# Feed-forward of an adaLN block on one core: a loop of 14 tiles per turn in place of 2

## The chip, the cores and the metric

The kernel runs on one core of one Trainium2 chip. The metric is the device time of one launch in microseconds (us). The core's engines take instructions from streams of their own: PE (matmul; its weight loads are shown as PEld), DVE (vector), ACT (scalar), POOL (GpSimd) and SP, which starts most of the DMAs. They meet at semaphores alone. What an engine's sequencer does by itself, such as register arithmetic, waits on a register's value and branches, is shown in the profile under the engine's name with a q behind it (DVEq, ACTq, PEldq) and isn't counted as busy.

## The reference

The block is one adaLN layer on x of shape (4, 2048, 256): attention with a learned bias, then a feed-forward part whose operands are rounded to FP4 in blocks of 16. The change touches the second part alone:

```python
def fp4_quant_dequant(x):
    xb = x.reshape(shape[:-1] + (shape[-1] // BLOCK, BLOCK))
    scale = jnp.max(jnp.abs(xb), axis=-1, keepdims=True) / 6.0
    scale = jnp.maximum(scale, jnp.float32(1e-12))
    xn = xb / scale
    idx = jnp.searchsorted(_MID, jnp.abs(xn))
    q = _GRID[idx] * jnp.sign(xn) * scale
    return q.reshape(shape)

gate = fp4_linear(x, w_gate)          # 256 -> 704
y = fp4_linear(x, w_up)               # 256 -> 704
h = jax.nn.silu(gate) * y
return fp4_linear(h, w_down)          # 704 -> 256

x = x + ga * attention(...)
h = _layernorm(x, axis=-1) * (1 + cb) + sb
x = x + gb * ffn(h, w_gate, w_up, w_down)
```

## The kernel before

The kernel first makes the modulation rows and the quantised weights, then the q, k and v projections, then the attention (written out in full, about 3.8 ms), and last the feed-forward, which takes the stretch from about 4190 us to the end.

The feed-forward works on T = 64 tiles of 128 tokens. One tile passes through four engines. ACT normalises it (`normalise`, L1195, into `h0`). DVE applies the modulation (`h1`, L1238, then `src[:, 0:D]`, L1245). DVE quantises the 960 columns of `src` in one pass of nine steps (L1254 to L1273): 256 columns are the input of one tile, and 704 are the hidden values of an earlier tile, so one pass serves both quantisations. PE transposes the result `qd` (`p_t`, L1291), ACT copies it to SBUF (`qT`, L1208 and L1209), PE multiplies the first 256 columns by the gate and up weights (`p_gu`, L1299), ACT takes the silu of the gate half (`gs`, L1212) and DVE multiplies it by the up half into `src[:, D:]` (L1242). PE multiplies the other 704 columns by the down weights (`p_dn`, L1308), DVE adds the residual (`residual`, L1231) and SP stores the tile (L1323).

`turn(t, u, has)` holds what one engine does for one t; u is the parity of t and picks one of two buffers, and has(k) tells whether tile t + k exists. Each engine issues its turns in the order of t, and every wait is a semaphore compared with a number made from t. Each step of the quantisation waits for the step before it, by `s_step`.

`tiles(eng, body)` (L1178) sets this order for DVE, ACT and PE alike: t from -3 to 1 is written out, then a loop `Fori(1, T // 2 - 2)` runs 29 turns of two tiles each, t = 2 to 59, and t = 60 to 63 is written out again. Inside the loop t is made from a register, so that waits and addresses need register instructions; where t is written out they are constants. At the end of each turn each of the three engines adds to its loop register, compares and branches back. SP has a loop of its own (L1320), which isn't touched.

Of the kernel before, what the change touches and what calls it, by code (L numbers as in the profile page):

```python
# [20 lines left out]
def adaln_block_kernel(nc, x_in, w_in, offs, amps, sharp, w_gate, w_up, w_down, c_in, wmod, out):  # L21
# [9 lines left out]
    T = B * NT  # L31
# [26 lines left out]
    with ctx:  # L58
# [1049 lines left out]
        with ExitStack() as st:  # L1108
# [4 lines left out]
            LAG = 3  # L1113
            MAGIC = 1.5 * 2.0 ** 22
            QOPS = 9
            wguT = sb("wguT", [P, FC, FW], fp32)
            wdT = sb("wdT", [P, FT, D], fp32)
            wdg = sb("wdg", [P, B, FT, D], fp32)
# [59 lines left out]
            def tiles(eng, body):  # L1178


                for t in range(-LAG, 2):
                    body(t, t % 2, lambda k, t=t: 0 <= t + k < T)
                with eng.Fori(1, T // 2 - 2) as t2:
                    for u in range(2):
                        body(t2 * 2 + u, u, lambda k: True)
                for t in range(T - 4, T):
                    body(t, t % 2, lambda k, t=t: 0 <= t + k < T)

            with nc.Block() as block:
                @block.scalar  # L1190
                def _(act):
                    def normalise(t, u):

                        act.wait_ge(s_mod, free2(t))
                        nc.scalar.activation(h0[:, u, :], row(X[:, bass.ds(t, 1), :]), ACT.Identity,  # L1195
                                             bias=nmr[:, bass.ds(t, 1)], scale=rstd[:, bass.ds(t, 1)]).then_inc(s_h0, 1)

                    def turn(t, u, has):
                        n = t + LAG

                        if has(4):
                            normalise(t + 4, u)
                        act.wait_ge(s_t, n + 1)
                        if has(1):
                            act.wait_ge(s_gu, ready(t + 1))
                        if not (isinstance(t, int) and t < 2):
                            act.wait_ge(s_dn, ready(t - 2))
                        nc.scalar.copy(qT[:, u, 0:TAIL_AT], p_t[:, u, 0:TAIL_AT])  # L1208
                        nc.scalar.copy(qT[0:FTAIL, u, TAIL_AT:], p_t[0:FTAIL, u, TAIL_AT:]).then_inc(s_tc, 1)  # L1209
                        if has(2):  # L1210
                            act.wait_ge(s_gu, ready(t + 2))
                            nc.scalar.activation(gs[:], p_gu[:, 0:FF], ACT.Silu).then_inc(s_gs, 1)  # L1212

                    for s in (s_h0, s_gs):
                        act.sem_inc(s, START)
                    normalise(0, 0)
                    tiles(act, turn)

                @block.vector
                def _(dve):  # L1220
                    def blocks(ap):
                        return ap.rearrange("p (n k) -> p n k", k=BLOCK)

                    def wide(ap):
                        return ap.unsqueeze(2).broadcast_to((P, QW // BLOCK, BLOCK))

                    def residual(t, v):

                        dve.wait_ge(s_dn, ready(t))
                        dve.wait_ge(s_out[v], 16 * (t // 2 + 1))  # L1230
                        nc.vector.tensor_tensor(res[:, v, :], p_dn[:, 0:D], row(X[:, bass.ds(t, 1), :]), ALU.add).then_inc(s_res, 1)  # L1231

                    def turn(t, u, has):
# [15 lines left out]
                        if has(-2):  # L1249
                            residual(t - 2, u)  # L1250
                        dve.wait_ge(s_step, n * QOPS + 1)
                        if has(0):
                            dve.wait_ge(s_hh, ready(t))
                        nc.vector.tensor_reduce(top[:], blocks(src[:]), AX.X, ALU.max, apply_absolute_value=True).then_inc(s_step, 1)  # L1254
                        dve.wait_ge(s_step, n * QOPS + 2)
                        nc.vector.tensor_scalar(top[:], top[:], 1.0 / 6.0, 1e-12, ALU.mult, ALU.max).then_inc(s_step, 1)  # L1256
                        dve.wait_ge(s_step, n * QOPS + 3)
                        nc.vector.reciprocal(inv[:], top[:]).then_inc(s_step, 1)  # L1258
                        dve.wait_ge(s_step, n * QOPS + 4)
                        nc.vector.tensor_tensor(blocks(xn[:]), blocks(src[:]), wide(inv[:]), ALU.mult).then_inc(s_step, 1)  # L1260
                        dve.wait_ge(s_step, n * QOPS + 5)
                        nc.vector.tensor_single_scalar(big[:].bitcast(i32), xn[:].bitcast(i32), 0x7F800000,  # L1262
                                                       ALU.bitwise_and).then_inc(s_step, 1)
                        dve.wait_ge(s_step, n * QOPS + 6)
                        nc.vector.tensor_scalar(big[:], big[:], 1.0, MAGIC, ALU.max, ALU.mult).then_inc(s_step, 1)  # L1265
# [9 lines left out]
                    for s in (s_hh, s_mod, s_res):  # L1275
                        dve.sem_inc(s, START)
                    tiles(dve, turn)
                    for t in (T - 2, T - 1):
                        residual(t, t % 2)

                @block.tensor
                def _(pe):
# [29 lines left out]
                    for s in (s_gu, s_dn):  # L1312
                        pe.sem_inc(s, START)
                    tiles(pe, turn)

                @block.sync
# [34 lines left out]
```

## Time and profile before

| What | us |
|---|---|
| Median of 3 runs (4907.35 to 4918.02) | 4915.01 |
| Profiled execution | 4909.24 |
| Its span, first to last instruction | 4907.5 |
| What lies around the span | 1.7 |
| Feed-forward loop, t = 2 to 59, on DVE (from the loop's first `h1` at 4284.06 to the first behind it at 4859.32) | 575.3 |
| One tile in the loop | 9.92 |

The page's table of slices cuts the span in 40; the last five belong to the feed-forward, and there DVE is at 9 of 10 while PE is at 8 and ACT at 2. A row of the timeline gives the start and the duration of an instruction and, in brackets, how long its engine was idle just before it and who ended that. The instruction queues of section 3 are the DMAs that bring an engine's own program into it; q8 and q14 are such queues.

### The profile page before, as it was taken

Reading aid. Unit: us, or ns where it says so; the run is one execution under the profiler, and the core shown is the slowest. Engines: PE = TensorE matmul, PEld = TensorE weight load, DVE = VectorE, ACT = ScalarE, POOL = GpSimd, SP = SyncE. Lnnn points to the kernel's source line nnn. Section 1 sums busy time; section 2 is a strip of 40 time slices with the busy share of each in tenths; the row PEclk is TensorE's granted clock in tenths of the full one; section 3 lists DMA queues with packets and bytes.
Section 4 is the critical chain, followed back from the end, with each engine's and each line's share of the span. In section 5 each row is a group of like instructions: output and inputs, shape, how many; then the busy total and the mean of one; then the engine's idle time right before and its main releaser. Section 6 shows DMA issues by size and latency. Waiting matters only on the chain. (4 is left out here: it accounts for less than half of the span.)

```text
span 4907.5 us, 154859 instructions
## 1 busy us (share of the span) xinstructions
PE 3966.6 (81%) x61720; PEld 1400.0 (29%) x61720; DVE 3389.8 (69%) x5892; ACT 2784.8 (57%) x5354; POOL 674.0 (14%) x2197
## 2 busy tenths in 40 slices
PE   2496888888888888888888888888888888388888
PEld 1262222222222222222222222222222222155555
DVE  7444666666666666666666666666666666699998
ACT  1253666666666666666666666666666666122222
POOL 0001111111111111111111111111111111100000
PEclk7697999999999999999999999999999999699999
DMA  2243101010111111111101010101111100000000
GB/s 91 81 165 109 43 18 43 18 43 23 44 25 36 30 30 34 26 36 24 47 19 44 18 43 18 43 18 43 24 43 25 36 18 10 32 14 13 13 14 14
DMA packets 235749, 179.99 MB, mean 37 GB/s; under 512 B 164705, under 2 KB 217825, under 8 KB 232673
## 3 DMA queue, kind: packets, MB, share of 16 engines
q1 hardware_dynamic: 226418, 118.78, 9.1%
q0 software_dynamic: 6144, 49.16, 4.3%
q8 instruction: 491, 8.04, 0.7%
q10 hardware_dynamic: 2544, 2.76, 0.2%
q14 instruction: 152, 1.25, 0.1%
HBM read 124.92 MB, written 44.64 MB: 35 GB/s over the span
## 5 line engine op out<-in xcount | busy, mean ns | idle before, releaser
L987 DVE CUSTOM_DVE_ANT_0 half_out<-p_max,sum_tab 128x1024 bf16<-128x1024 f32 x2048 | 2452.0, 1223 | 1228.8 <-PE p_max L767 1213.2
L927 ACT ACTIVATE probs<-p_log 128x512 f32<-128x512 f32 x4096 | 2271.7, 602 | 1229.7 <-PE p_log L788 1214.7
L767 PE MATMUL p_max<-k_st,q_st 48*32 48x512 f16 x16384 | 1281.5, 392 | 433.0 <-PEq L761 378.4
L779 PE MATMUL p_log<-q_st,k_st 50*32 50x512 f16 x16384 | 1288.5, 392 | 167.6 <-PEq L757 85.2
L788 PE MATMUL p_log<-bias_tab,pick 64*32 64x512 f16 x16384 | 1288.4, 385 | 22.3 <-issue 21.8
L798 PE MATMUL p_acc<-probs,v_st 128*32 128x512 f32 x8192 | 1145.8, 625 | 4.5 <-issue 3.6
L767 PEld LDWEIGHTS p_max<-k_st,q_st 48*32 48x32 f16 x16384 | 317.0, 91 | 1556.3 <-issue 1481.2
L779 PEld LDWEIGHTS p_log<-q_st,k_st 50*32 50x32 f16 x16384 | 373.6, 90 | 577.0 <-issue 554.0
L788 PEld LDWEIGHTS p_log<-bias_tab,pick 64*32 64x32 f16 x16384 | 363.0, 91 | 86.3 <-issue 61.5
L1049 POOL TENSOR_SCALAR neg_max<-row_max 128x4 f32<-128x4 f32 x256 | 56.3, 220 | 2206.3 <-DVE row_max L996 2206.3
L1299 PE MATMUL p_gu<-wguT,qT 128*128 128x512 f32 (+1 forms) x768 | 321.8, 569 | 0.3 <-DVE src L1242 0.3
L798 PEld LDWEIGHTS p_acc<-probs,v_st 128*32 128x32 f32 x8192 | 166.6, 108 | 447.0 <-issue 446.6
L1208 ACT COPY qT<-p_t 128x896 f32<-128x896 f32 x67 | 60.8, 907 | 267.6 <-PE p_t L1291 267.6
L1308 PE MATMUL p_dn<-wdg,qT 128*128 (+3 forms) x768 | 191.2, 391 | 2.3 <-ACT qT L1209 2.3
L1291 PE MATMUL p_t<-ident,qd 128*128 128x128 f32 (+1 forms) x536 | 75.9, 287 | 141.2 <-DVE qd L1273 141.2
L1299 PEld LDWEIGHTS p_gu<-wguT,qT 128*128 128x128 f32 x768 | 142.0, 192 | 155.2 <-issue 124.7
L1212 ACT ACTIVATE gs<-p_gu 128x704 f32<-128x704 f32 x64 | 48.5, 758 | 240.5 <-PE p_gu L1299 240.5
L987 DVE DVE_READ_ACCUMULATOR2_ANT half_max<- 128x1 f32 x2048 | 170.1, 83 | 0.0
L811 PE MATMUL p_log<-ident,accT 128*128 128x128 f32 x1024 | 168.1, 286 | 0.6 <-issue 0.3
L1073 POOL TENSOR_TENSOR o_n<-o_sum,den 128x64 f32<-128x64 f32 x256 | 75.1, 293 | 665.1 <-DVE den L1001 665.1
L1308 PEld LDWEIGHTS p_dn<-wdg,qT 128*128 128x128 f32 (+1 forms) x768 | 141.8, 191 | 54.7 <-issue 21.5
L932 ACT COPY accT<-p_acc 128x512 f32<-128x512 f32 x256 | 149.1, 582 | 1.3 <-PE p_acc L798 1.3
(130 smaller groups left out, 2636.4 us busy)
## 6 DMA issues: line engine op xcount, KB each, us to landing
sum_tab<-g_sum_scr POOLq DMA_DIRECT2D x64, 496.0 KB, 4.8
q_st<-q_scr SPq DMA_DIRECT2D x384, 64.0 KB, 2.2
k_st<-k_scr SPq DMA_DIRECT2D x384, 64.0 KB, 2.2
q_st<-shiftT SPq DMA_DIRECT2D x1024, 1.0 KB
bias_tab<-g_scr POOLq DMA_DIRECT2D x64, 254.0 KB, 5.3
q_scr<-part SPq DMA_DIRECT2D x32, 384.0 KB, 2.4
k_scr<-part SPq DMA_DIRECT2D x32, 384.0 KB, 2.7
X<-in_L_attn_x SPq DMA_DIRECT2D x16, 512.0 KB, 8.8
```

The lines of the kernel that those rows point to most:

```text
L767: last = nc.tensor.matmul(p_max[g * COLS:(g + 1) * COLS, slot, part * CH:(part + 1) * CH], q_st[r * ROWS:r * ROWS + STACK, u, at + g * COL ...
L779: nc.tensor.matmul(p_log[g * COLS:(g + 1) * COLS, bank_of(POS_LOG[kt]), :], k_st[r * ROWS:r * ROWS + rows, u, at:at + COLS], q_st[r * ROWS ...
L788: last = nc.tensor.matmul(p_log[g * COLS:(g + 1) * COLS, bank_of(POS_LOG[kt]), :], pick[r * ROWS:(r + 1) * ROWS, :], bias_tab[r * ROWS:(r ...
L798: last = nc.tensor.matmul(p_acc[g * VW:(g + 1) * VW, :], v_st[:, u, kt, :], probs[:, kt, :], start=(j == 0), stop=(j == NQ - 1), tile_posi ...
L811: last = nc.tensor.transpose(p_log[:, bank, t * P:(t + 1) * P], accT[:, pr, t * P:(t + 1) * P], ident[:])
L927: nc.scalar.activation(probs[:, kt, :], p_log[:, bank_of(POS_LOG[kt]), :], ACT.Exp).then_inc(s_bank, 1)
L932: nc.scalar.copy(accT[:, pr, :], p_acc[:, :]).then_inc(s_acc, 1)
L987: nc.vector.tensor_tensor_reduce(out=half_out[:, hf, :], in0=p_max[:, hf, :], in1=sum_tab[:, hs, at:at + HW], scale=1.0, scalar=-3.0e38, o ...
L1073: nc.gpsimd.tensor_tensor(o_n[:], o_sum[:, :, 0:HD], den[:].unsqueeze(2).broadcast_to((P, TPC, HD)), ALU.mult).then_inc(s_norm, 1)
L1291: last = nc.tensor.transpose(p_t[0:rows, u, k * P:(k + 1) * P], qd[:, u, k * P:k * P + rows], ident[:])
L1299: last = nc.tensor.matmul(p_gu[:, at:end], qT[:, 1 - u, f * P:(f + 1) * P], wguT[:, f, at:end], start=(f == 0), stop=(f == FC - 1))
L1308: last = nc.tensor.matmul(p_dn[:, 0:D], qT[0:rows, u, D + k * P:D + (k + 1) * P], gain, start=(k == 0), stop=(k == FT - 1))
```

## The change

The loop's turn holds 14 tiles in place of 2. The loop still begins at t = 2, has (64 - 6) // 14 = 4 turns, t = 2 to 57, and t = 58 to 63 is written out: six tiles in place of four. All three engines share `tiles`, so all three loops change. Nothing else differs; line numbers behind L1115 move by one.

```diff
             QOPS = 9
+            TURN = 14
@@
-                with eng.Fori(1, T // 2 - 2) as t2:
-                    for u in range(2):
-                        body(t2 * 2 + u, u, lambda k: True)
-                for t in range(T - 4, T):
+                with eng.Fori(0, (T - 6) // TURN) as m:
+                    for u in range(TURN):
+                        body(m * TURN + u + 2, u % 2, lambda k: True)
+                for t in range(2 + (T - 6) // TURN * TURN, T):
                     body(t, t % 2, lambda k, t=t: 0 <= t + k < T)
```

In the program's listing the loop of DVE grows from 68 instructions to 464, that of ACT from 26 to 170, and that of PE from 71 to 520 rows (159 to 1136 instructions as the engine runs them, since a matmul row is a weight load and a matmul, twice for a float32 product). The loops of four turns branch back three times, those of 29 turns 28 times.

On DVE, this is the end of the second tile and of the loop's body before; ISA and REGISTER_ALU are the sequencer's register work, and the last row is already the written-out part:

```order
L1272 ISA
L1273 TENSOR_TENSOR qd<-xn,top 128x960
L1183 REGISTER_ALU
L1183 COMPARE_AND_BRANCH
L1238 TENSOR_TENSOR h<-h,mod_row 128x256
```

Now the second tile's end is followed by the third tile within the same body, and the pair of loop instructions stands only behind the fourteenth tile:

```order
L1273 ISA
L1274 TENSOR_TENSOR qd<-xn,top 128x960
L1238 ISA
L1239 ISA
L1239 REGISTER_ALU
L1239 TENSOR_TENSOR h<-h,mod_row 128x256
```

What moved is the branch alone: a tile has the same 13 engine instructions, the same waits and the same register work around `h1`.

On PE, this is the down product of the first tile of a body before, whose batch number t // 16 takes one register instruction per product:

```order
L1304 ISA
L1308 ISA
L1308 MATMUL p_dn<-wdg,qT 128x256
L1308 ISA
L1308 MATMUL p_dn<-wdg,qT 128x256
L1308 ISA
```

And this is the same place now, as it already stood in the second tile before:

```order
L1305 ISA
L1309 ISA
L1309 MATMUL p_dn<-wdg,qT 128x256
L1309 ISA
L1309 REGISTER_ALU
L1309 MATMUL p_dn<-wdg,qT 128x256
L1309 ISA
L1309 REGISTER_ALU
```

Five register instructions were added to each of these tiles on PE's sequencer; the matmuls are the same.

## Rows read from the trace of the kernel before

**Rows 1.** Busy time by engine in 100 us of the loop.

```profile
core 0: us, PE busy (x) PEld busy (x) DVE busy (x) ACT busy (x) POOL busy (x), PEclk, DMA share, GB/s
4500.00:4600.00 100.00, 89.09 (x325) 52.64 (x323) 96.19 (x131) 23.47 (x40) 0.00 (x0) 1.00 0.04 13
```

**Rows 2.** Waits, 4300 to 4850 us: who for whom, us, times, longest.

```profile
PE p_t L1291 <- DVE qd L1273: 61.1, 56, 1.1
```

**Rows 3.** Timeline of DVE: inside a turn, then across a branch.

```profile
4530.99 1.16 DVE L1273 TENSOR_TENSOR qd<-xn,top 128x960 f32<-128x960 f32 x1
4532.07 0.42 DVE L1238 TENSOR_TENSOR h<-h,mod_row 128x256 f32<-128x256 f32 x1
...
4540.91 1.16 DVE L1273 TENSOR_TENSOR qd<-xn,top 128x960 f32<-128x960 f32 x1
4541.98 0.42 DVE L1238 TENSOR_TENSOR h<-h,mod_row 128x256 f32<-128x256 f32 x1
```

**Rows 4.** Line L1183: count, ns min/median/max, first and last start.

```profile
L1183 DVEq COMPARE_BRANCH  x29: 50/56/74, 4303.0 to 4858.3; - x29
...
L1183 PEldq COMPARE_BRANCH  x29: 83/215/231, 4308.3 to 4863.7; - x29
...
L1183 ACTq COMPARE_BRANCH  x29: 40/53/53, 4310.4 to 4865.7; - x29
```

**Rows 5.** Chain of work, in time, at the two places of rows 3.

```profile
4531.58 0.49 issue
...
4541.41 0.15 DVEq L1238
...
4541.88 0.10 issue
```

**Rows 6.** Timeline of DVE: a last tile in the loop, a written-out one.

```profile
4856.95 1.16 DVE L1269 TENSOR_TENSOR xn<-xn,big 128x960 f32<-128x960 f32 x1
4858.24 1.16 DVE L1273 TENSOR_TENSOR qd<-xn,top 128x960 f32<-128x960 f32 x1
...
4866.86 1.16 DVE L1269 TENSOR_TENSOR xn<-xn,big 128x960 f32<-128x960 f32 x1
4868.06 1.16 DVE L1273 TENSOR_TENSOR qd<-xn,top 128x960 f32<-128x960 f32 x1
```

**Rows 7.** The page's DMA queues, whole span: packets, MB, share of engines.

```profile
q8 instruction: 491, 8.04, 0.7%
...
q14 instruction: 152, 1.25, 0.1%
```

**Rows 8.** DMA queues, 4296.3 to 4296.8 us, in the loop's first turn.

```profile
q14 instruction: 1, 0.01, 4.8%
```

**Rows 9.** DMA queues, 4310 to 4860 us: the only queue with packets.

```profile
q1 hardware_dynamic: 7920, 7.21, 3.9%
```

**Rows 10.** DMA queues, 254 to 357 us: all that had packets.

```profile
q1 hardware_dynamic: 17024, 16.78, 46.1%
q14 instruction: 1, 0.01, 0.0%
```

**Rows 11.** Busy time by engine in one turn of PE's projection loop.

```profile
253.70:305.60 51.90, 51.90 (x226) 34.75 (x225) 20.70 (x49) 30.69 (x45) 0.00 (x0) 1.00 0.46 162
```

**Rows 12.** DMA issues on the page: KB each, us to landing.

```profile
q_st<-q_scr SPq DMA_DIRECT2D x384, 64.0 KB, 2.2
...
f_raw<-in_L_ffn_w_gate SPq DMA_DIRECT2D x1, 64.0 KB, 4.2
```

**Rows 13.** Line L1183 in the window 4500 to 4512 us: PE's branch.

```profile
L1183 PEldq COMPARE_BRANCH  x1: 215/215/215, 4506.7 to 4506.7; - x1
```

**Rows 14.** Timeline: PE's and ACT's first work behind their branches.

```profile
4512.45 1.09 PE L1291 MATMUL p_t<-ident,qd 128*128 128x128 f32 x8 [1.09 <-DVE qd L1273]
...
4529.16 0.60 ACT L1195 ACTIVATE h<-X,nmr,rstd 128x256 f32 x1
```

**Rows 15.** Timeline: a DVE wait, behind PE's last tile at half clock.

```profile
4273.93 1.97 PE L1291 MATMUL p_t<-ident,qd 128*128 128x128 f32 x8 [3.42 <-DVE qd L1273]
...
4284.06 0.42 DVE L1238 TENSOR_TENSOR h<-h,mod_row 128x256 f32<-128x256 f32 x1 [0.57 <-ACT h L1195]
```

## The prediction

> **What bounds the kernel now.** I began with the busy times in the feed-forward loop, since the change touches nothing else [rows 1]. DVE is busy 96.2 us of 100, PE 89.1, ACT 23.5. Then the waits of the same stretch [rows 2]: there are seven entries in all, none has DVE as the one that waits, and PE waits for DVE's `qd` once in every tile, for up to 1.1 us. So DVE is the bound, and a tile takes what DVE needs for its 13 instructions: 4532.07 to 4541.98, 9.91 us, from one `h1` to the next [rows 3]. Only what shortens or lengthens DVE's row of instructions can move the time; what happens on PE or ACT must first use up their room ahead of DVE.
>
> The question of this change is therefore what a branch costs DVE now, and what it will cost with a body of 464 instructions.
>
> **What the branches cost now.** From the start of `qd` (L1273) to that of the next `h1` (L1238) it is 4532.07 - 4530.99 = 1.08 us inside a turn, and 4541.98 - 4540.91 = 1.07 us across the branch [rows 3]. The two are the same, although DVE's sequencer does more in the second: the branch itself is 56 ns [rows 4], and it sits in a gap before it reaches the register work of `h1`. The chain shows where this goes: inside a turn the sequencer is done and 0.49 us pass until `h1` starts, across the branch 0.10 us [rows 5]. `qd` runs 1.16 us, and that covers the branch. Twenty-five taken branches fewer on DVE save nothing. Without that cover they would be worth 25 x (0.49 - 0.10) = 9.8 us, and that is the most that could come out of them.
>
> The Trainium skill (Advanced Engine Details and Errata, Control Flow Timing) gives about 108 ns for a compare-and-branch, twice the 56 ns of the row. By its price the 25 branches would be 2.7 us if they lay open; the trace shows that they don't.
>
> The branches of PE and ACT are covered too. PE's sequencer runs ahead: its branch is at 4506.7 [rows 13], and the next thing that needs it is the transposition at 4512.45, which waits for `qd` anyway [rows 14]. That is 5.7 us of room. The five register instructions that are new in half of PE's tiles stand already in the other half, and tiles of both kinds take 9.91 or 9.92 us, so they cost nothing.
>
> **Two tiles more are written out.** In the loop 4858.24 - 4856.95 = 1.29 us lie between the starts of L1269 and L1273; in the first written-out tile it is 4868.06 - 4866.86 = 1.20 us [rows 6]. There a register wait drops out (L1272). Two tiles move from the loop to the written-out part: -0.2 us.
>
> **The program must be brought back.** This is the term that matters. An engine's program comes in by DMA, in pieces. On q8, 8.04 MB / 491 packets is 16.4 KB per packet; on q14, 1.25 MB / 152 is 8.2 KB [rows 7]. The listing has 61,905 rows for PE, which grow to some 126,000 instructions, and 19,525 for the other four engines: 64 bytes an instruction, so 256 instructions per piece on q8, which is PE's, and 128 on q14, for the others. These counts leave no room for a second fetch of anything: in the kernel before no loop is ever fetched twice. In the loop this is seen directly: two packets of q14 come in its first turn, that of 4296.4 us among them [rows 8], and from 4310 to 4860 us only the stores' queue has packets [rows 9].
>
> How much does an engine keep? PE's projection loop is the longest that the trace has. One turn runs 226 matmuls and 225 weight loads [rows 11], about 481 instructions with the waits, and counted from the packets it touches three pieces, with a fourth on its way. In the 103 us behind its first branch back, with the second one in their middle, no packet of PE's queue came [rows 10]. So PE keeps at least four pieces. For DVE the longest loop before is 134 instructions, two pieces and one ahead; whether DVE keeps more isn't shown.
>
> With the change DVE's loop is 464 instructions, 3.6 pieces. It starts some 80 instructions into a piece (the packet at 4296.4 us comes when DVE is about 50 instructions into its loop), so it touches five, and with the next one fetched ahead it needs six. If DVE keeps four pieces of its size, as PE shows for its own, the first piece is gone when the branch goes back, and DVE stands still until it is fetched again. This happens at three branches. ACT's 170 instructions touch three pieces, with one ahead four, which just fits; PE's 1136 touch five or six, and if they don't fit, 5.7 us of room cover a fetch.
>
> The price of one fetch isn't in the trace. The packet alone takes 4.8% of 16 engines x 0.5 us = 0.38 us [rows 8]; that is the bound from below. The nearest whole transfers are loads of 64 KB from DRAM: 2.2 us from issue to landing on a busy queue of like loads, 4.2 us for one that stands alone [rows 12]. A fetch stands alone but is eight times smaller; I take the middle, 3.2 us, with 0.4 and 4.2 as ends. Of this DVE hides what the branch leaves of `qd`: register work of `h1` begins at 4541.41 and takes 0.15 us, `h1` starts at 4541.98 [rows 3, 5], so some 0.4 us. What lies open is 2.8 us per branch, 3 x 2.8 = 8.4 us, with 0 and 3 x 3.8 = 11.4 us as ends.
>
> Does PE's clock fall in such a pause? At 4273.93 PE, 3.4 us idle, ran its transpositions at half clock (1.97 us in place of 1.09) and DVE then waited 0.57 us for `h0` [rows 14, 15]. A pause here makes PE's 1.1 us of idle time into some 3.9 us. That would be up to 3 x 0.6 = 1.7 us more; I take 0, because in every tile PE waits and not DVE [rows 2], so that a late PE first gives up its own 1.1 us, and keep 1.7 for the range.
>
> **The sum.** 0 (branches) - 0.2 (two tiles) + 8.4 (three fetches) = +8.2 us. On the profiled execution: 4909.2 + 8.2 = 4917.4 us. The median of the runs is 5.8 us above that execution, so 4915.0 + 8.2 = 4923.2 us. That is +0.17%, inside the 0.2% (9.8 us) that a measurement of this kernel can tell from no change, though near its edge.
>
> **Rivals.**
> *The loop stays in.* If DVE keeps six pieces or more, no fetch happens and the sum is -0.2 us: 4914.8 us. For it: no loop of before was ever fetched twice. Against it: none of them was this long. The Trainium skill (Runtime: NRT & Kernel Launch, Instruction fetch mechanics) gives 32 KiB for most engines, 512 instructions, which 464 would fit; the same section has pieces of 16 KiB and two of them held, and a branch to a target outside them fetches. The trace has 8.2 KB on q14, and PE holding four. Chance 0.15.
> *The fetch is dearer.* The same mechanism, at the same three branches of DVE, at 3.7 us or more: then 3 x 3.3 - 0.2 is 9.7 us and the change is slower by 0.2%. At the upper end, with PE's clock, it is 11.4 + 1.7 - 0.2 = 12.9: 4928 us. For it: lone transfers at 4.2 us and above [rows 12]. Against it: the piece is small. Chance 0.28.
> *The fetching falls out of step.* If after a branch back nothing is fetched ahead, each of the five pieces costs an open fetch in turns two to four: 3 x 5 x 2.8 - 0.2 = 41.8 us, 4957 us. Against it: pieces come without a pause in straight code. Chance 0.05.
> *The branches do cost.* The 25 of them give up to 9.8 us: 4905 us. Against it: 1.08 against 1.07 us [rows 3]. Chance 0.02.
>
> **How the numbers follow.** The forecast has 0.50 and comes out within 0.2%; so does the loop that stays in (0.15). Slower by over 0.2% are the dearer fetch and the one out of step, 0.33; faster is what is left, 0.02. The runs' own scatter shifts a little between these: faster 0.03, same 0.63, slower 0.34. The range runs from the loop that stays in, less the scatter of the median (4908), to the dearer fetch at its upper end with some scatter (4934); the case out of step is left out.
>
> **What would show it.** In the changed profile: three packets of q14 in the middle of the loop, some 139 us apart, just behind DVE's branches; three gaps of 2 to 4 us between `qd` and `h1` there, in place of 1.08 us, and 9.92 us for all other tiles; PE idle before the transpositions of these tiles; 1.20 us before L1273 in six tiles at the end. No packets and no gaps would mean that the loop stays in; gaps at other places than the branches, that the fetching is out of step. A gap on ACT at its branch that reaches DVE would be a term that I left out.

## The result, and the profile after

| | before | after |
|---|---|---|
| Median of 20 runs each, us | 4910.93 (4902.09 to 4922.19) | 4919.75 (4910.14 to 4929.48) |
| Ratio, 95% interval | | 1.0018 (1.0010 to 1.0025) |
| Profiled execution, span, us | 4907.5 | 4920.4 |

The change makes the kernel slower by 8.8 us, 0.18%. The forecast was 8.2 us, 0.17%, and a time of 4923.2 us; the measured one is 4919.75 us. The two times differ by the kernel before: its median was 4915.0 us over three runs and is 4910.9 over twenty.

The spans of single executions also differ ahead of the feed-forward, in code that is the same. So the stretch that the change touches is measured by itself: from the first to the last start of the block maximum (L1254, L1255 after), which DVE runs once in each of its 67 turns. The two lines that follow are those of before and of after; behind the count stand ns min/median/max and the first and last start in us.

```profile
L1254 DVE TENSOR_REDUCE top<-src x67: 1141/1145/1153, 4238.1 to 4888.5; 128x60 f32<-128x960 f32 x67
```

```profile
L1255 DVE TENSOR_REDUCE top<-src x67: 1140/1142/1153, 4242.4 to 4901.6; 128x60 f32<-128x960 f32 x67
```

That is 650.4 us before and 659.2 us after: 8.8 us more. The waits of after, 4305 to 4855 us, show where they go. Before there was no entry with DVE as the one that waits [rows 2]; now there are three:

```profile
DVE h L1239 <- issue: 6.9, 3, 2.3
DVE h L1239 <- ACT h L1196: 0.6, 1, 0.6
DVE top L1255 <- issue: 0.2, 1, 0.2
```

"Issue" is time in which DVE waited for nothing that the profile shows: no semaphore, just the next instruction. It happens three times, and the timeline of DVE shows the first and the third:

```profile
4426.93 1.16 DVE L1274 TENSOR_TENSOR qd<-xn,top 128x960 f32<-128x960 f32 x1
4430.39 0.42 DVE L1239 TENSOR_TENSOR h<-h,mod_row 128x256 f32<-128x256 f32 x1 [2.30 <-issue]
...
4710.38 1.16 DVE L1274 TENSOR_TENSOR qd<-xn,top 128x960 f32<-128x960 f32 x1
4713.88 0.42 DVE L1239 TENSOR_TENSOR h<-h,mod_row 128x256 f32<-128x256 f32 x1 [2.34 <-issue]
```

From `qd` to `h1` it is 3.46 and 3.50 us, where it was 1.07 us across a branch [rows 3]. The chain of work at the first place says what lies between:

```profile
4426.93 0.07 DVE qd L1274
...
4427.03 0.07 DVEq L1184
4427.11 2.90 issue
4430.00 0.07 DVEq L1184
...
4430.12 0.15 DVEq L1239
```

DVE's sequencer branches at 4427.03 and gets its next instruction at 4430.00. Before, the chain had 0.23 us there:

```profile
4541.01 0.06 DVEq L1183
4541.06 0.23 issue
4541.29 0.06 DVEq L1183
```

What it waited for is on the instruction queue. These are all packets from 4427 to 4431 us, then those from 4428 to 4429 and from 4430 to 4431 us:

```profile
q14 instruction: 2, 0.02, 1.4%
```

```profile
q14 instruction: 1, 0.01, 3.4%
```

```profile
q14 instruction: 1, 0.01, 2.1%
```

Two packets come just behind the branch, the second when DVE is already at work again, and in a stretch which had none before [rows 9] there are now 23 (4310 to 4860 us), while PE's queue has four:

```profile
q1 hardware_dynamic: 7920, 7.21, 3.9%
q14 instruction: 23, 0.19, 0.1%
q8 instruction: 4, 0.07, 0.0%
```

The rest of the 8.8 us is smaller. Behind each gap PE, idle for some 2.4 us, ran part of its gate and up product at half clock. The first line is that product in an ordinary tile of before, the others are those behind the three gaps:

```profile
4503.59 4.99 PE L1299 MATMUL p_gu<-wguT,qT 128*128 128x512 f32 x12
```

```profile
4431.67 6.61 PE L1300 MATMUL p_gu<-wguT,qT 128*128 128x512 f32 x12 [2.35 <-DVE src L1243]
```

```profile
4572.90 7.67 PE L1300 MATMUL p_gu<-wguT,qT 128*128 128x512 f32 x12 [2.35 <-DVE src L1243]
4580.40 2.95 PE L1309 MATMUL p_dn<-wdg,qT 128*128 x12
```

```profile
4715.16 6.51 PE L1300 MATMUL p_gu<-wguT,qT 128*128 128x512 f32 x12 [2.39 <-DVE src L1243]
```

The busy times of ten us behind the first and the second gap, with the columns of [rows 1], give PE a granted clock of 0.83 and of 0.68 in the mean, where it was 1.00 before:

```profile
4431.00:4441.00 10.00, 9.33 (x25) 5.05 (x25) 9.62 (x14) 1.33 (x2) 0.00 (x0) 0.83 0.04 13
4572.00:4582.00 10.00, 9.10 (x20) 4.82 (x21) 9.24 (x13) 1.32 (x2) 0.00 (x0) 0.68 0.04 13
```

Before, ACT had `h0` ready 2.3 us ahead of DVE's `h1` (4529.16 + 0.60 to 4532.07) [rows 3, 14]. That covers the 1.6 and 1.5 us by which the first and the third product are longer, but not the 2.7 us of the second: there DVE waits 0.60 us for `h0`, and the tile takes 10.9 us. Why the clock was lower behind the second gap, after the same idle time, isn't shown.

The bill of the profiled execution, each term against the profile of before: three gaps, 2.4 us each, +7.2; the tile behind the second, 10.9 in place of 9.9 us, +1.0; two more tiles written out, 9.81 in place of 9.92 us, -0.2; the tiles t = -1 and 1, ahead of the loop's first branch, +0.8. Sum 8.8. The last of them isn't the change's: before and the kernels below that have the same code there take between 20.1 and 21.1 us for these two tiles.

### The profile page after: what moved, and what is told of

Its sections match the earlier page's. It is cut to its first block and busy times, and to the rows that moved or that the text cites. A ratio compares the mean times of both kernels' runs of the same rounds, so it can differ in the third digit from the quotient of the medians.

```text
span 4920.4 us, 154778 instructions
## 1 busy us (share of the span) xinstructions
PE 3972.7 (81%) x61720; PEld 1406.2 (29%) x61720; DVE 3390.8 (69%) x5892; ACT 2777.6 (56%) x5354; POOL 670.2 (14%) x2197
```

## The experiments

Each ratio is against the kernel before on the same chip, with its 95% interval in brackets.

Two theories stand against each other at first. By the one, DVE has to fetch the first piece of its own loop at each branch back, since it keeps four pieces of 128 instructions and the loop needs more. By the other, PE or ACT, whose loops have grown as well, hold DVE up.

### DVE's loop alone, and the other two alone

`tiles` takes the number of tiles per turn as an argument; its loop is that of the change, with `turn` in place of `TURN`. In the first kernel DVE has 14 and ACT and PE have 2:

```diff
-            def tiles(eng, body):
+            def tiles(eng, body, turn):
@@
-                    tiles(act, turn)
+                    tiles(act, turn, 2)
@@
-                    tiles(dve, turn)
+                    tiles(dve, turn, 14)
@@
-                    tiles(pe, turn)
+                    tiles(pe, turn, 2)
```

> DVE's loop alone has 14 tiles per turn; ACT and PE keep 2. Theory (DVE must fetch the first piece of its loop again at each branch back): the three gaps of about 2.4 us between qd and h1 stay, three pairs of q14 packets just behind DVE's branches stay, no further packet on q8 inside the loop; time 7 to 9 us above the kernel before. Rival (the long loop of PE or ACT is what holds DVE up): no gaps, time within 2 us of before.

Measured: 4944.2 us against 4934.8 us for the kernel before on the same chip, ratio 1.0019 (1.0007 to 1.0032). The waits of DVE are those of the full change:

```profile
DVE h L1238 <- issue: 6.7, 3, 2.3
DVE h L1238 <- ACT h L1195: 0.5, 1, 0.5
```

The 67 turns take 657.9 us, 7.5 more than before.

In the second kernel the numbers are turned round: DVE 2, ACT and PE 14.

```diff
-                    tiles(act, turn, 2)
+                    tiles(act, turn, 14)
@@
-                    tiles(dve, turn, 14)
+                    tiles(dve, turn, 2)
@@
-                    tiles(pe, turn, 2)
+                    tiles(pe, turn, 14)
```

> DVE's loop keeps 2 tiles per turn; ACT and PE have 14. Theory: no gap over 0.2 us between qd and h1 at any branch, 9.92 us for each tile of the loop, time within 2 us of before. Rival (PE or ACT): three gaps of about 2.4 us, time 7 to 9 us above before.

Measured: 4932.0 us, ratio 0.9996 (0.9985 to 1.0008). No entry of its waits has DVE as the one that waits, and the stretch of the 67 turns is 650.5 us, as before. Its queues from 4320 to 4880 us:

```profile
q8 instruction: 4, 0.07, 0.1%
q14 instruction: 2, 0.02, 0.0%
```

The four on q8 come in the loop's first turn alone, the last at 4437 us; the PE loop of 1136 instructions then goes round three times without another. The two on q14 come by 4439 us, in the first turn of ACT's loop, so that ACT's loop of 170 instructions stays in too. So the whole loss is in DVE's loop. The rival falls, and PE is seen to keep a loop of five pieces or more.

### How much DVE keeps: ten and eight tiles per turn

```diff
-            TURN = 14
+            TURN = 10
```

> All three loops have 10 tiles per turn: five turns, four branches back; 12 tiles are written out in place of 4. DVE's loop is 332 instructions; it starts some 80 into a piece, touches four pieces, and with one ahead needs five. If DVE keeps four pieces: four gaps of about 2.4 us, 4 x 2.4 - 8 x 0.1 = +8.8 us against before, up to 1 us more per branch where PE's clock falls. If DVE keeps five or more: no gap, -0.8 us.

Measured: 4945.5 us against 4934.8, ratio 1.0027 (1.0017 to 1.0037). The waits of DVE from 4350 to 4920 us:

```profile
DVE h L1239 <- issue: 8.8, 4, 2.3
DVE h L1239 <- ACT h L1196: 2.3, 4, 0.7
DVE top L1255 <- issue: 0.8, 4, 0.2
```

Four branches, four gaps, and in each turn behind the first there are five packets on q14: the four pieces that the loop touches and the one ahead. Here PE's product behind each gap took 7.62 to 7.71 us, and each cost DVE a second wait, so that the tile behind a gap takes 10.9 us. In the profiled execution the 67 turns take 663.5 us, 13.1 more than before: 4 x 2.4 + 4 x 1.0 - 8 x 0.1 = 12.8.

```diff
-            TURN = 10
+            TURN = 8
```

> All three loops have 8 tiles per turn: seven turns, six branches back; 6 tiles are written out. DVE's loop is 266 instructions, touches three pieces, and with one ahead needs four. If DVE keeps four pieces: no gap at any branch, -0.2 us against before. If a loop of more than two pieces is already too long: six gaps of about 2.4 us, +14.2 us.

Measured: 4935.8 us, ratio 1.0004 (0.9994 to 1.0014). There are six branches back and no gap: all tiles of the loop take 9.92 us, no wait of DVE is listed, and the 67 turns take 650.5 us. From 4340 to 4880 us DVE's queue has one packet, in the first turn:

```profile
q8 instruction: 2, 0.03, 0.0%
q14 instruction: 1, 0.01, 0.0%
```

So with three pieces touched and one fetched ahead the loop stays in, and with four touched and one ahead it doesn't: DVE keeps four pieces, 512 instructions. The Trainium skill (Runtime: NRT & Kernel Launch, Instruction fetch mechanics) gives 512 instructions for most engines; the total agrees with the runs. Its pieces of 16 KiB, which the prediction quotes, don't: DVE's program comes 8.2 KB at a time [rows 7].

### The same loop, moved by 60 instructions

If pieces count and not the length, then the loop of ten tiles, 332 instructions, should stay in when it is moved so that it touches three pieces. Sixty instructions are added to DVE's program at a place where DVE has nothing to do, some 4 ms ahead:

```diff
+            s_pad = sem("s_pad")
@@
                         sp.wait_ge(s_gst, 48)
+                    @block.vector
+                    def _(dve):
+                        for _k in range(60):
+                            dve.sem_inc(s_pad, 1)
```

> 10 tiles per turn as in the run before it, with 60 semaphore instructions added to DVE's program long ahead (where DVE waits for SP's stores), so that DVE's loop of 332 instructions starts some 12 instructions into a piece in place of 80 and touches three pieces, four with the one ahead. Theory (DVE keeps four pieces): the four gaps of about 2.4 us vanish, -0.8 us against before. Rival (the length of the loop decides, not where it lies): four gaps, +9 to +13 us.

Measured: 4902.4 us against 4912.3, ratio 0.9978 (0.9964 to 0.9992). The four gaps are gone; DVE has no entry among the waits, and from 4360 to 4800 us no packet comes on q14:

```profile
q1 hardware_dynamic: 6480, 5.90, 4.0%
q8 instruction: 1, 0.02, 0.0%
```

This settles that the place of the loop decides along with its length. But the gain, 9.9 us with an interval from 3.9 to 17.7, is far more than the expected 0.8 us. The 67 turns take 650.3 us, 0.1 less than before: the eight tiles more that are written out give the 0.8, and the tiles t = -1 and 1 take 0.7 more, within their scatter. What was missed lies ahead of them. DVE's loop over the layer norm's statistics, 32 turns of 8 instructions, went faster, and from the first statistics to the first block maximum it is 30.9 us in place of 36.5. A run further down takes this up.

### No loop

Against the kernel before:

```diff
-                for t in range(-LAG, 2):
-                    body(t, t % 2, lambda k, t=t: 0 <= t + k < T)
-                with eng.Fori(1, T // 2 - 2) as t2:
-                    for u in range(2):
-                        body(t2 * 2 + u, u, lambda k: True)
-                for t in range(T - 4, T):
+                for t in range(-LAG, T):
                     body(t, t % 2, lambda k, t=t: 0 <= t + k < T)
```

> The feed-forward has no loop: all 67 turns are written out, with constants in place of registers. Theory: no branch, no gap over 0.2 us; 58 tiles of 9.81 us in place of 9.92 us, -6.2 us against before. Rival (more program to bring in costs time): pieces come every 30 to 40 us and any wait for one would show as gaps at their boundaries; time at or above before.

Measured: 4905.9 us against 4912.3, ratio 0.9988 (0.9977 to 1.0000): -6.4 us, as expected, with an interval from 0 to -11.3. The 67 turns take 643.7 us. All tiles in the middle take 9.81 or 9.82 us, and no boundary of a piece shows a gap, though the program of the engines now streams in (4300 to 4860 us):

```profile
q8 instruction: 15, 0.25, 0.2%
q14 instruction: 10, 0.08, 0.1%
```

Fetching ahead in straight code is free here; it is only the branch back to what has been dropped that waits.

The kernel after, with one turn of 58 tiles:

```diff
-            TURN = 14
+            TURN = 58
```

> One turn of 58 tiles: the long body with its register work, but no branch back is taken. Theory (the branch back is what costs, not the length): no gap over 0.2 us, 9.92 us per tile, time within 2 us of before. Rival (a long body costs by itself): gaps or longer tiles inside the body.

Measured: 4908.7 us, ratio 0.9987 (0.9977 to 0.9997). No gap, but this run doesn't answer what was asked: with a single turn the loop's number has one value, and the built program has constants in place of nearly all register work, so its tiles take 9.81 us and it is the kernel without a loop over again (its 67 turns take 643.7 us). That a long body with register work costs nothing by itself is seen in the full change, where the tiles between two branches take 9.92 us each, but for the one behind the second gap.

### The loop of eight instructions

The kernel before, with the sixty instructions and nothing else:

> The kernel before with the same 60 semaphore instructions in DVE's program and nothing else, so that its statistics loop of 8 instructions no longer lies across the end of a piece. Theory (each pass over the end of a piece costs DVE's sequencer some 0.1 us, even where the piece is held): turns of 0.79 us in place of 0.99, 32 x 0.2 = -6 us up to DVE's first h1, tiles of 9.92 us as before; -6 us in all. Rival (the gain of 10 us seen with 10 tiles per turn and these instructions is scatter): no change.

Measured: 4911.3 us against 4919.5, ratio 0.9983 (0.9972 to 0.9994). The 67 turns take 650.4 us, as before. The medians differ by 8.2 us, with an interval from 3.0 to 13.8. The statistics by line, first in the kernel before and then in this one (4195 to 4245 and to 4248 us; busy us, mean ns, idle ahead):

```profile
L1168 DVE BATCH_NORM_STATS2 ln_stat<-X x64 | 25.6, 426 | 5.9 <-issue 5.9
```

```profile
L1174 DVE BATCH_NORM_STATS2 ln_stat<-X x64 | 23.8, 417 | 1.1
```

And in time, three turns before, and eleven statistics of the kernel with the sixty instructions as one row:

```profile
4219.39 0.81 DVE L1168 BATCH_NORM_STATS2 ln_stat<-X  x2 [0.19 <-issue]
4220.38 0.80 DVE L1168 BATCH_NORM_STATS2 ln_stat<-X  x2 [0.19 <-issue]
4221.37 0.80 DVE L1168 BATCH_NORM_STATS2 ln_stat<-X  x2 [0.19 <-issue]
```

```profile
4217.74 4.37 DVE L1174 BATCH_NORM_STATS2 ln_stat<-X  x11
```

A turn takes 0.99 us before and 0.79 us here. The same loop stands once more in the kernel before, for the first layer norm, and there it is 24.9 us from the first start of its 64 statistics to the last, against 24.6 here and 31.1 in the loop ahead of the feed-forward. So it is not the loop that pays but its place:

```profile
L312 DVE BATCH_NORM_STATS2 ln_stat<-X x64: 408/418/430, 108.3 to 133.2; - x64
```

That the place is the end of a piece is an estimate. DVE runs 77 instructions between this loop and that of the feed-forward, which by the prediction's count starts some 80 into a piece; so a piece ends within the eight. And before, two packets of q14 come within the first turns of the loop, where here it is one. Nothing is fetched later, and yet each turn before pays 0.2 us more. Of the 6.6 us that the statistics gain, 5.3 are left at the first block maximum, since DVE's first two sums behind them now meet POOL's last products and take 1.16 and 0.68 us in place of 0.27 each.

The two loops can both be written out; this is the edit to that of the statistics, beside that of the feed-forward above:

```diff
-                    with dve.Fori(0, T // 2) as t2:
-                        for u in range(2):
-                            last = nc.vector.bn_stats(row(ln_stat[:, bass.ds(t2 * 2 + u, 1), :]), row(X[:, bass.ds(t2 * 2 + u, 1), :]))
-                        last.then_inc(s_bns, 1)
-                    dve.wait_ge(s_bns, T // 2)
+                    for t in range(T):
+                        last = nc.vector.bn_stats(row(ln_stat[:, t:t + 1, :]), row(X[:, t:t + 1, :]))
+                    last.then_inc(s_bns, 1)
+                    dve.wait_ge(s_bns, 1)
```

> The feed-forward written out, and the loop of 32 turns of DVE's two statistics instructions ahead of it (L1166 in the kernel before) written out too. Theory: -6.2 us from the written-out tiles; the 64 statistics follow each other every 0.4 us in place of 0.5, 32 x 0.2 = 6.3 us less up to DVE's first h1 unless POOL's products end later; in all -10 to -13 us against before. Rival (POOL's products or the barrier end that stretch): -6 us as with the feed-forward alone.

Measured: 4911.7 us against 4919.5, ratio 0.9982 (0.9970 to 0.9994). That is below before, where the change was above it. In its profile the 67 turns take 644.1 us and the stretch from the first statistics to the first block maximum 31.2 us in place of 36.5, so 11.6 us less in all; the medians differ by 7.7 us, within the interval. The statistics are done after 20.9 us, but DVE then runs into POOL's products: its first sum takes 5.14 us, where it took 0.27 before, and ends as POOL's last large product does. The sum before, then this kernel:

```profile
4233.12 0.27 DVE L103 TENSOR_TENSOR ln_tmp<-ln_stat 128x64 f32<-128x64 f32 x1
```

```profile
4237.27 5.14 DVE L103 TENSOR_TENSOR ln_tmp<-ln_stat 128x64 f32<-128x64 f32 x1
4238.74 0.71 POOL L1160 TENSOR_TENSOR wdg<-wdT,mod_row 64x256 f32<-64x256 f32 x1
4239.42 2.87 POOL L1158 TENSOR_TENSOR wdg<-wdT,mod_row 128x1280 f32<-128x1280 f32 x1
...
4242.44 0.69 DVE L104 TENSOR_TENSOR ln_tmp<-ln_stat 128x64 f32<-128x64 f32 x1
```

## Why the prediction was right

*The bound.* DVE was named as the bound, with everything else moving the time only through it. Shown: with ACT and PE alone changed, the time stays.

*The branches now.* Costed at nothing, because `qd` covers them. Shown: with 8 tiles per turn there are 6 branches back in place of 28 and the 67 turns take 650.5 us, against 650.4.

*The written-out tiles.* Costed at 0.1 us each. Shown at full size by the kernel without a loop: 6.7 us in its profile, of which 58 tiles give 5.8 and the tiles ahead of the loop the rest.

*The fetch.* The mechanism was right: DVE keeps four pieces, read off PE's loop by analogy, and the loops of ten and eight tiles and the moved loop confirm it. The size was off. The prediction took 3.2 us for a fetch and 2.8 us left open; measured are 2.9 us from the branch to the next instruction, of which the branch had 0.2 already, and 2.4 us open. The term is 7.2 us, not 8.4, and the dearer fetch of the rivals didn't come. One sign was wrong as well: three packets of q14 in the middle of the loop were expected, and eighteen came, since with the first piece the others are gone too.

*PE's clock.* Taken as 0, with up to 1.7 us kept for the range. PE's clock fell behind all three gaps and cost 1.0 us in the profiled execution, behind the one with the longest product; with ten tiles per turn it cost as much behind all four. The reason given for 0, that a late PE first gives up its own 1.1 us of idle time, is where this step failed: the product itself gets longer, and what covers that is the 2.3 us by which `h0` is early. An addition of 1.6 us stays within it, one of 2.7 us doesn't. So the sum came out close partly because two misses, -1.2 and +1.0 us, cancel. That the medians too differ by 8.8 us is chance in part: 0.8 of the 8.8 us in the profile isn't the change's, and the interval of the ratio is 4.9 to 12.3 us.

*PE's idle time* was expected ahead of the transpositions. It is ahead of the gate and up product (2.35 us, waiting for `src`), since `qd`, which the transpositions need, is issued ahead of the branch.

*ACT and PE.* Both loops stay in. For ACT the prediction said so; for PE, which it left open and covered with 5.7 us of room, no second fetch came at all.

*The rivals.* A loop that stays in would have had no q14 packets behind the branches. Fetching out of step would have put gaps at each piece: DVE does fetch its whole loop again in every turn, six packets a turn, but only the first of them is waited for.

## What to carry to other kernels

Before a loop body is lengthened, count each engine's instructions in it, and ask whether the body's pieces plus the one fetched ahead are still held; where the branch is already hidden behind a running instruction, there is nothing to win, and past that size each branch back waits for a fetch, which was seen here on DVE, the bound, at 2.4 us a turn. If the program's size allows, write such a loop out altogether: that removes the branch, the fetch and the register work at once. A change of less than 0.2% is read from the stretch that it touches, in the trace, and not from the whole time alone.

## What the runs showed of the hardware

- DVE's sequencer keeps four pieces of its program, of 128 instructions each. PE's keeps a loop of 1136 instructions whole; where its limit lies isn't shown.
- A branch back to a piece that is gone takes DVE 2.9 us to its next instruction, where it takes 0.2 us otherwise.
- A loop of 8 instructions pays 0.2 us per turn, 25% of it, for its place alone, by the estimate above because it lies across the end of a piece that is held. Sixty idle instructions put 4 ms ahead of it made the kernel 0.17% faster. An unrelated edit can do the same, either way, and would be taken for the effect of that edit.
- A pause of 2.4 us on DVE can cost a second time: PE idles, its granted clock falls to half (1.2 GHz) for part of the next product, and where that makes the product 2.7 us longer, DVE waits another 0.6 us for what comes of it; 1.6 us longer cost nothing.
